# Scores and row maxima in f32 row tiles instead of one stacked bf16 product

**Trace summary.** One profiled execution on the slowest core, in us unless ns is written; L12 is line 12 of the kernel. 1 busy time (PEld: TensorE's weight loads), 2 busy tenths in 40 slices (PEclk: granted clock), 3 DMA queues, 4 the chain that ended last, 5 costly groups with the idle time before them and its releaser, 6 DMA issues.

```text
span 1173.0 us, 33327 instructions
## 1 busy us (share of the span) xinstructions
PE 1112.7 (95%) x12645; PEld 878.9 (75%) x12645; DVE 921.3 (79%) x3080; ACT 690.0 (59%) x1574; POOL 357.2 (30%) x591
## 2 busy tenths in 40 slices
PE   3789999999999999999999999879999999999978
PEld 2456767667667767767776765559999999999968
DVE  3868888888888888888888887357888888888767
ACT  2256666666666666666666666635555555555556
POOL 2113334333333333333333423241222212221280
PEclk8679999999999999999999999999999999999989
DMA  7433543544443544454354342351221110100025
GB/s 154 82 95 92 124 120 91 122 118 105 118 118 105 113 120 112 109 123 114 98 122 118 98 114 73 109 153 57 75 61 30 30 29 26 30 30 26 25 84 205
DMA packets 113525, 109.31 MB, mean 93 GB/s; under 512 B 14550, under 2 KB 106198, under 8 KB 110294
## 3 DMA queue, kind: packets, MB, share of 16 engines
q1 hardware_dynamic: 111376, 107.07, 35.1%
q10 hardware_dynamic: 1990, 0.12, 0.1%
HBM read 69.13 MB, written 37.75 MB: 91 GB/s over the span
## 4 chain that ended last, share of the span: by engine, by line
PE 90%; DVE 3%; DMA 2%; issue 2%; ACT 1%; POOL 1%; SPq 0%; ACTq 0%; DVEq 0%; POOLq 0%
PE bank L601 14%; PE bank L805 11%; PE bank L615 10%; PE bank L648 10%; PE bank L660 10%; PE bank L762 7%; PE bank L770 5%; PE bank L715 5%; PE bank L749 5%; PE bank L593 5%; PE bank L629 2%; PE bank L694 2%; PE bank L834 1%; PE bank L844 1%; PE bank L856 1%
## 5 line engine op out<-in xcount | busy, mean ns | idle before, releaser
L1181 DVE TENSOR_REDUCE late<-bank 128x2 f32<-128x512 f32 x512 | 346.6, 684 | 104.4 <-PE bank L660 98.2
L865 ACT ACTIVATE pool<-bank 128x512 f32<-128x512 f32 x512 | 292.8, 600 | 171.5 <-PE bank L648 171.3
L660 PE MATMUL bank<-late,pool 96*128 96x256 bf16 x1024 | 202.2, 280 | 16.6 <-DVE late L1181 8.6
L648 PE MATMUL bank<-pool,late 97*128 97x512 bf16 x512 | 196.2, 385 | 4.7 <-ACT pool L865 1.2
L660 PEld LDWEIGHTS bank<-late,pool 96*128 96x128 bf16 x1024 | 97.1, 100 | 108.0 <-DVE late L1181 20.9
L865 ACT ACTIVATE xres<-bank 128x64 f32<-128x64 f32 x256 | 57.1, 223 | 149.1 <-PE bank L805 147.0
L865 ACT ACTIVATE late<-bank 128x512 f32<-128x512 f32 (+1 forms) x160 | 84.8, 530 | 75.5 <-PE bank L615 52.1
L615 PE MATMUL bank<-pool,late 128*32 128x256 f32 x2048 | 125.9, 387 | 0.5 <-ACT pool L865 0.5
L337 POOL TENSOR_SCALAR ln<-ln 128x2 f32<-128x2 f32 x64 | 14.6, 228 | 343.3 <-DVE ln L1079 343.3
L805 PE MATMUL bank<-uh,Apart 128*128 128x32 f16 x3060 | 116.8, 177 | 2.0 <-DVE uh L1266 1.8
L1266 DVE TENSOR_TENSOR uh<-attn,xres 128x64 f16<-128x64 f32 x255 | 59.0, 231 | 58.7 <-ACT xres L865 58.6
(11 more groups left out here) (130 smaller groups left out, 2255.7 us busy)
## 6 DMA issues: line engine op xcount, KB each, us to landing
pool<-q_parts SPq DMA_DIRECT2D x192, 128.0 KB, 4.0
q_parts<-late SPq DMA_DIRECT2D x96, 128.0 KB
xin<-in_x_dram SPq DMA_DIRECT2D x32, 256.0 KB, 3.2
xres<-in_x_dram SPq DMA_DIRECT2D x32, 256.0 KB, 2.8
cin<-in_ctx_dram SPq DMA_DIRECT2D x32, 256.0 KB, 3.1
x_rows<-xres SPq DMA_DIRECT2D x32, 256.0 KB, 2.1
inp_parts<-inp SPq DMA_DIRECT2D x32, 256.0 KB, 3.3
xin<-x_rows SPq DMA_DIRECT2D x64, 128.0 KB, 2.4
```

What stands on the lines that cost most here:

```text
L648: pe.matmul(sbank[step % 2][:, :], kb[0:MROW + 1, r, kt * P:(kt + 1) * P], qx[0:MROW + 1, r, h:h + 2, :], start=True, stop=True).then_inc( ...
L660: ins = pe.matmul(mbank[step % 2][:, e * S:(e + 1) * S], qx[0:MROW, r, h + e, m * P:(m + 1) * P], kb[0:MROW, r, :], start=True, stop=True)
L865: act.activation(dst, src, func, **kw).then_inc(V(signal), 1)
L1181: dve.tensor_reduce(mx[:, s.ring(MAXES, 2), H * m + h:H * m + h + 2], mbank[step % 2][:, :].rearrange("p (e q) -> p e q", e=2), AX_X, ALU. ...
```

**Starting point.**

| what | before |
|---|---|
| median of 3 runs | 1174.11 us (1173.67 to 1176.56) |
| the profiled execution: its time, its span | 1174.76 us, 1173.0 us |
| busy: TensorE (PE), VectorE (DVE), ScalarE (ACT), GpSimd (POOL) | 1112.7, 921.3, 690.0, 357.2 us |
| from 400 to 600 us, of 200 us: PE, DVE, ACT, POOL busy | 198.54, 169.47, 131.27, 72.06 us |
| the same stretch: granted TensorE clock | 1.00 |
| the same product (WiT) of two successive slots starts at | 426.03 and 448.38 us |
| in DVE's splits (from 400 to 488 us), mean of one: L1095, L1100, L1102, L1107, L1196 | 404, 282, 483, 476, 419 ns |
| POOL's L357 and L361, ACT's split of q (L865, 128x512 bf16 from f32) | 1157, 1160, 622 ns |

**Reference program.**

```python
x = x + attn(layernorm(x), ...)
# attn:
q = (x @ wq + bq).reshape(B, S, H, Hd)      # 32, 256, 16, 16
k = x @ wk + bk                             # 32, 256, 16
v = x @ wv + bv
scores = jnp.einsum('bqhd,bkd->bhqk', q, k) / jnp.sqrt(jnp.float32(D))
attn = jax.nn.softmax(scores, axis=-1)
out = jnp.einsum('bhqk,bkd->bqhd', attn, v).reshape(B, S, D)
return out @ wo + bo
# then a gated recurrence over the 256 rows of all batches, and an int8 feed-forward layer
```

**Change tried.** q is stored once as f32 and loaded into four groups of 16 partitions, at 0, 32, 64 and 96: the heads h with h % 4 in (0, 1) at 0 and 64, the others at 32 and 96. k is copied once, as f32, to the same four places. Groups 0 and 1 (with a 17th row for the negated maximum) make scores, groups 2 and 3 the transposed scores, each group into a bank of its own. In each even step, eight products of 256 columns go out together, two for each group; nothing of this is done in the odd steps. ACT and DVE take the two banks of each burst one after the other. The splits of q and k on ACT, DVE and POOL are gone.

```diff
-Q_PART = [0, 0, 0, 1, 1, 2]
-K_PART = [0, 1, 2, 0, 1, 0]
+K_PART = [0]
 MROW = HD * len(K_PART)
+GROUPS = 4
+ROWS = P // GROUPS
+V_AT = P - HD
...
-        qx = pool[:, 0:8192].bitcast(BF16).rearrange("p (r h q) -> p r h q", r=RING, h=H)
+        qx = pool[:, 0:8192].rearrange("p (r h q) -> p r h q", r=RING, h=H // 2)
...
-                    pl.tensor_tensor(qres[:, :, :], qf[:, :, :], qpart[:, 0], ALU.subtract).then_inc(V("q_res"), 1)
...
-                    pl.tensor_tensor(qpart[:, 2], qres[:, :, :], qpart[:, 1], ALU.subtract).then_inc(V("q_low"), 1)
...
+            def store_q(r):
+                sp.dma_start(q_dram[r].rearrange("d (m g) q -> g d m q", m=KD), qf[:, :, :]).then_inc(V("q_stored"), 16)
+
+            def load_q(r, i):
+
+                sp.dma_start(qx[ROWS * i:ROWS * i + HD, r].rearrange("p (a e) q -> p a e q", e=2),
+                             q_dram[r].rearrange("d (a two e) q -> two d a e q", two=2, e=2)[i % 2]).then_inc(q_loaded[r], 16)
...
+            def pairs(s, step):
+
+                scores, maxes = s.active(SCORES), s.active(MAXES)
+                if scores:
+                    if step == 0:
+                        r = s.ring(SCORES)
+                        pe.wait_ge(max_loaded[r], s.ring_count(SCORES, 32))
+                        pe.wait_ge(V("kv_copied"), s.count(SCORES, 1, 1))
+                    wait(pe, V("probs_ready"), s.count(SCORES, STEPS, step))
+                if maxes:
+                    if step == 0:
+                        r = s.ring(MAXES)
+                        pe.wait_ge(q_loaded[r], s.ring_count(MAXES, 64))
+                        pe.wait_ge(V("kv_copied"), s.count(MAXES, 1, 1))
+                    wait(pe, V("max_taken"), s.count(MAXES, STEPS, step))
+                for e in range(2):
+                    if scores:
+                        r, g, kt, pair = s.ring(SCORES), step // 8, step % 8 // 4, step % 4
+                        for i in range(2):
+                            rows = slice(ROWS * i, ROWS * i + MROW + 1)
+                            ins = pe.matmul(sbank[i][:, e * S:(e + 1) * S], kb[rows, r, kt * P:(kt + 1) * P],
+                                            qx[rows, r, 4 * g + pair + e, :], start=True, stop=True)
+                            if e == 1:
+                                ins.then_inc(V("scores_ready"), 1)
+                    if maxes:
+                        r, m, x = s.ring(MAXES), step // 8, step % 8
+                        for i in range(2):
+                            rows = slice(ROWS * (2 + i), ROWS * (2 + i) + HD)
+                            ins = pe.matmul(mbank[i][:, e * S:(e + 1) * S], qx[rows, r, x + e, m * P:(m + 1) * P],
+                                            kb[rows, r, :], start=True, stop=True)
+                            if e == 1:
+                                ins.then_inc(V("max_scores"), 1)
...
-                        wait(pe, V("probs_ready"), s.count(SCORES, STEPS, step - 1))
-                        h = 8 * g + 2 * pair
-                        pe.matmul(sbank[step % 2][:, :], kb[0:MROW + 1, r, kt * P:(kt + 1) * P],
-                                  qx[0:MROW + 1, r, h:h + 2, :],
-                                  start=True, stop=True).then_inc(V("scores_ready"), 1)
...
-                        wait(pe, V("max_taken"), s.count(MAXES, STEPS, step - 1))
-                        m, h = step // 8, 2 * (step % 8)
-                        for e in range(2):
-                            ins = pe.matmul(mbank[step % 2][:, e * S:(e + 1) * S], qx[0:MROW, r, h + e, m * P:(m + 1) * P],
-                                            kb[0:MROW, r, :], start=True, stop=True)
-                        ins.then_inc(V("max_scores"), 1)
+                    if step % 2 == 0:
+                        pairs(s, step)
...
-                        copy(prob[:, g, kt, 2 * pair:2 * pair + 2, :],
-                             sbank[step % 2][:, :].rearrange("p (h q) -> p h q", h=2), "probs_ready", ACT.Exp,
-                             scale=1.0 / D ** 0.5)
+                        for i in range(2):
+                            act.wait_ge(V("scores_ready"), s.count(SCORES, STEPS, step + i + 1))
+                            copy(prob[:, g, kt, 2 * (pair + i):2 * (pair + i) + 2, :],
+                                 sbank[i][:, :].rearrange("p (h q) -> p h q", h=2), "probs_ready", ACT.Exp,
+                                 scale=1.0 / D ** 0.5)
...
-                        dve.tensor_reduce(mx[:, s.ring(MAXES, 2), H * m + h:H * m + h + 2],
-                                          mbank[step % 2][:, :].rearrange("p (e q) -> p e q", e=2), AX_X, ALU.max)\
-                           .then_inc(V("max_taken"), 1)
+                        for i in range(2):
+                            dve.wait_ge(V("max_scores"), s.count(MAXES, STEPS, step + i + 1))
+                            dve.tensor_reduce(mx[:, s.ring(MAXES, 2), H * i:H * (i + 1)].rearrange("p (x m) -> p x m", m=KD)
+                                              [:, x:x + 2, m],
+                                              mbank[i][:, :].rearrange("p (e q) -> p e q", e=2), AX_X, ALU.max)\
+                               .then_inc(V("max_taken"), 1)
...
-                    if s.active(QKV):
-                        for n in {6: (0,), 7: (1, 2), 8: (3,), 9: (4,)}.get(step, ()):
-                            k_step(s, n)
...
-                        dve.tensor_copy(qpart[:, 1], qres[:, :, :]).then_inc(V("q_mid"), 1)
```

More of the change, by code:

```diff
@@ L135, in sem @@
             return st.enter_context(nc.semaphore(name))
-        q_dram = nc.dram_tensor("q_parts", (RING, 3, HD, H, S), BF16).ap()
+        q_dram = nc.dram_tensor("q_heads", (RING, HD, H, S), F32).ap()
         x2_dram = nc.dram_tensor("x2_rows", (S, B, D), F32).ap()
@@ L174, in bass_decoder_layer @@
         kv_bias = sb("kv_bias", [P, 1])
-        masks = sb("masks", [P, 4])
         bi_c = sb("bi_c", [P, KD])
@@ L197, in bass_decoder_layer @@
         qres = early("qres", [KD, S])
[L198 to L201, removed]
+        kb = early("kb", [RING, S])
         vst = early("vst", [RING, KD, 32])
         mx = early("mx", [2, P])
-        mneg = sb("mneg", [32, P], BF16)
+        mneg = sb("mneg", [32, P])
         pvs = early("pvs", [2 * S])
@@ L246, in bass_decoder_layer @@
             ln1_stats ln1_moments ln1_eps ln1_rstd xhat_ready xhatT_ready
-            q_biased q_high q_res q_mid q_low high_stored mid_stored low_stored k_steps v_ready
+            q_biased q_stored v_ready
             max_scores max_taken max_row scores_ready probs_ready pv_ready pv_copied sums_inv heads_ready
@@ L287, in bass_decoder_layer @@
         block = st.enter_context(nc.Block())
-        N_QKV = 1 + KD + 1 + 2 * KD + 2
+        N_QKV = 1 + KD + 2 * KD + 1 + GROUPS + 2
         N_LOADS = 2 + 5 + 4 * KD + KD + 2
@@ L352, in body @@
                     ins.then_inc(V("bias_added"), 1)
-                if s.active(QKV):
-                    pl.wait_ge(V("q_high"), s.count(QKV, 1, 1))
-                    wait(pl, V("q_low"), s.count(QKV, 1, 0))
-                    pl.tensor_tensor(qres[:, :, :], qf[:, :, :], qpart[:, 0], ALU.subtract).then_inc(V("q_res"), 1)
-                    pl.wait_ge(V("q_mid"), s.count(QKV, 1, 1))
-                    pl.wait_ge(V("q_res"), s.count(QKV, 1, 1))
-                    wait(pl, V("low_stored"), s.count(QKV, 16, 0))
-                    pl.tensor_tensor(qpart[:, 2], qres[:, :, :], qpart[:, 1], ALU.subtract).then_inc(V("q_low"), 1)
                 if s.active(TAIL):
@@ L380, in _ @@
             pl.wait_ge(V("setup_e"), 3)
+            pl.wait_ge(V("q_stored"), 16 * B)
             pl.tensor_scalar(qf[:, :, :], AT[:, :, :], -1.0, None, ALU.mult).then_inc(V("a_scaled"), 1)
@@ L430, in load_weights @@
                     load(bq_c[:, k:k + 1], bq[k * P:(k + 1) * P].rearrange("(p a) -> p a", a=1))
-                load(masks[:, :], row_masks)
+                sp.wait_ge(V("wkv_zero"), 2)
+                for i in range(GROUPS):
+                    load(kv_bias[ROWS * i:ROWS * i + HD, :], bk.rearrange("(p a) -> p a", a=1))
+                for i in range(2):
+                    load(kv_bias[ROWS * i + MROW:ROWS * i + MROW + 1, :], row_masks[MROW:MROW + 1, 3:4])
                 for (dst, _, _), src in zip(turned, (Wi, Wg, A, Bm, Wo)):
@@ L489, in body @@
                     sp.wait_ge(V("max_row"), s.count(MAXROW, 1, 1))
-                    for k in range(KD):
-                        sp.dma_start(qx[MROW:MROW + 1, r, :, k * P:(k + 1) * P], mneg[H * k:H * (k + 1), :])\
-                          .then_inc(max_loaded[r], 16)
+                    for i in range(2):
+                        sp.dma_start(qx[ROWS * i + MROW:ROWS * i + MROW + 1, r].rearrange("p x (m q) -> p (x m) q", m=KD),
+                                     mneg[H * i:H * (i + 1), :]).then_inc(max_loaded[r], 16)
                 if s.active(QKV):
                     r = s.ring(QKV)
[L496 to L501, removed]
```

(66 more changed lines are left out.)

**Effect.** Change in run time: +20.2%.

The changed kernel takes 1411.51 us (median of 4 runs, 1407.88 to 1419.6) against 1174.01 us: the ratio is 1.202, 95% interval 1.1994 to 1.2047, 237.5 us slower. The profiled execution of the changed kernel took 1407.88 us.

The account below looks back on a forecast made before the run. TensorE was taken to bound the 32-batch stage. Waits of +2.8 us less 2.2 us of saved products gave +0.6 us a slot, +18 us over some 30 slots: 1191 us, range 1147 to 1250.

Parts of the forecast that it names:

- the price of an f32 product: TensorE's score and maxima products: 0.216 us per f32 product of 256 columns, so a burst of 0.6 us against 0.88.
- Row tiles overlap as column tiles do: TensorE's bursts: if so, a burst is two rounds, 2 x 0.234 us, plus a loss of about 0.1 us.
- Changing between full array and tiles costs about 0.1 us: TensorE, each burst: about 0.1 us lost on entering and leaving the tiles, included in the 0.6 us burst.
- The waits for both banks: TensorE idle behind bursts 14, 10 and 4: 1.6, 0.9 and 0.7 us, some 0.4 of it there before; +2.8 a slot.
- The light slots at both ends can't make it less: Slots at both ends of the 32-batch stage: they cannot reduce the +18 us; no size of their own given.
- The removed splits of q and k: About 2.4 us of VectorE, 2.3 of GpSimd, 0.6 of ScalarE and many DMAs, said to be not on the path.

**Why the prediction was wrong.**

**The forecast.** It said 1191 us, between 1147 and 1250, slower being the likelier side. Measured: 1411.51 us. The side was right, the size far off.

**The step that failed: the price of an f32 product.** The prediction read 1.73 us for "eight f32 products of 256 columns", 0.216 each. The row says x8, but the code of that dense product has two times two products: four. An f32 product appears as two instructions in the trace, and costs 0.43 us, four times the 0.11 us of 256 bf16 columns. The same miscount was in the column-tiled row: 16 products in 32 instructions. From it came a burst (the eight products of an even step) of two rounds of four tiles, 0.6 us, 0.28 less than two old steps; measured were four rounds, 1.07 us, 0.19 more. So what was to give 2.2 us in each slot (the 16 steps in which one batch enters the pipeline) took 1.5. With the right count the same sum gives a burst of 16 instructions, in four rounds of 0.234 us, plus 0.1, about 1.03 us, and a slot of 22.36 + 2.8 + 8 x 0.15 = 26.4 us, against 27.06 measured. It comes this near in part by luck: its waits are too long and it leaves out the neighbours of a burst. And in 30 slots it gives only +121 us, a kernel of 1295 us. The other half of the miss lies in two terms that the prediction put at nothing, the ends of the pipeline and the clock, told below.

**The main cause of the outcome** is this f32 price: four tiles give back a factor of four, and f32 takes it. With the changed kernel's products reading the upper halves of q and k as bf16, and all else as in the change, the burst fell from 1.07 to 0.34 us, a full-clock slot from 27.06 to 21.40 us, and the kernel from 1411.51 to 1185.64 us, 226 of the 237.5 us. The rule is also in the Trainium skill (FP8 and Floating Point Precision, TensorE Precision Notes): true f32 is four passes through the array. The trace agrees: 0.43 us against 0.11.

**Row tiles overlap as column tiles do: right.** Four instructions in four row groups start within about 0.01 us of each other, and rounds are 0.215 us apart.

**Changing between full array and tiles costs about 0.1 us: right in kind, too small.** The kernel before, with one small row-tiled product added in every second step, took 1209.99 us instead of 1172.77, 0.15 us for each time in and out. In the changed kernel a burst takes 0.21 us beyond its four rounds (1.07 - 4 x 0.215), and the work beside it is longer by about 0.1 us more.

**The waits for both banks: right at two places of three.** The prediction put idle time of 1.6, 0.9 and 0.7 us behind the bursts of steps 14, 10 and 4 of a slot. The trace has waits of 1.54 and 0.73 us behind 14 and 10 and none behind 4. There the longer bursts gave VectorE time: with bf16 products a wait of 0.28 us appears behind 4. The burst schedule alone, with the old bf16 products, made a slot 1.36 us longer and the kernel 1225.94 us.

**"The light slots at both ends can't make it less": right in sign, unpriced.** They gave 36.5 us at the start and 36.7 in the last four slots. There little other work stands behind a burst to cover its length and the hand-over, and the granted clock was lower: 0.64 against 0.83 before from 50 to 100 us, 0.83 against 1.00 in the last four slots. bf16 operands took back 30.7 and 29.5 us of these; the burst schedule alone, with the old products, had added only 7.5 at each end. How the remainder divides between longer bursts and the clock wasn't separated.

**Left out: the clock.** The granted clock was taken as 1.00. After some pauses of about 1.6 us it was at 0.50 for some 3 or 6 us, which made 34 us in the 27 middle slots. With reductions and exponentials cut to an eighth, and with them the long pauses, it stayed at 1.00 from 200 to 800 us and the kernel took 1286.93 us.

**The removed splits of q and k, said to be off the path:** VectorE's busy time fell from 921.3 to 858.9 us and GpSimd's from 357.2 to 281.8, while TensorE's rose from 1112.7 to 1270.0. That fits, but no run put the splits back, so what they are worth isn't shown.

The parts don't add up to one sum. bf16 operands take off 226 us, short readers 125, and both act on the same light slots: a shorter burst and a faster reader shorten the same loop. What the numbers show is that the bf16 products alone undo nearly all of the loss, and that nothing else tried does.

**What to carry to other kernels.**

Before you divide a row of the profile by its count, count the calls in the code: a product may be several instructions, and an error of two in a unit price is an error of two in everything built on it. Price f32 against bf16 by the time per column of both in the same trace: here 0.43 against 0.11 us for 256 columns, so six stacked bf16 products in one pass of 96 rows cost a quarter of one f32 product. Four row tiles only just made that up (four rounds of 0.215 us against 0.88), and entering and leaving the tiles came on top. And when work is bunched so that both buffers must be free at once, look first at the places of the schedule, and at the light ends of a pipeline, where nothing else fills the loop.

**What the runs showed that I had not expected.**

- A pause of about 1.6 us on TensorE, in a stretch that was otherwise busy, was followed in 13 of 27 slots by a fall of the granted clock from 1.00 to 0.50, for about 3 or 6 us (283 to 289 us in the changed kernel). It did not fall in steady slots of the burst schedule with the old products (pauses of 1.0 us), nor with the f32 tiles and short reductions and exponentials (pauses of 0.6 us). So row tiles alone don't bring it about; whether the longer pause would without them wasn't tried.
- Row tiles with f32 operands keep the full factor of four: rounds of four instructions at 0.215 us, the pace of one such instruction in the full array (1.73 / 8).
- A bf16 operand read from the upper half of each f32 number, with a gap behind every element, showed little penalty: the second round of a burst starts 0.13 us behind the first, where 256 columns take 0.11.
